# Two gate-bias steps on VectorE, gated products in channel pairs, and two banks summed from the products

**Profile.** One profiled execution on the slowest core, in us unless ns is written; L12 is line 12 of the kernel. 1 busy time (PEld: TensorE's weight loads), 2 busy tenths in 40 slices (PEclk: granted clock), 3 DMA queues, 4 the chain that ended last, 5 costly groups with the idle time before them and its releaser, 6 DMA issues.

```text
span 144.2 us, 2376 instructions
## 1 busy us (share of the span) xinstructions
PE 110.6 (77%) x800; PEld 93.4 (65%) x800; DVE 109.1 (76%) x204; ACT 88.9 (62%) x180; POOL 109.8 (76%) x115
## 2 busy tenths in 40 slices
PE   0462996779999699999762599458999699899920
PEld 0342995427776698899751599424777499799910
DVE  0586269979999279785799547988999918969593
ACT  3010279998988887446343038998899988463400
POOL 4972988779999999199960672859999998749960
PEclk9999999599999999999999659999999999999996
DMA  4999002779000000000000000586500000002434
GB/s 118 360 347 398 24 0 61 180 158 193 0 0 7 0 0 0 0 5 0 0 0 0 0 5 0 120 182 151 129 2 5 2 0 0 5 0 110 181 140 151
DMA packets 20695, 10.93 MB, mean 76 GB/s; under 512 B 17323, under 2 KB 17579, under 8 KB 20684
## 3 DMA queue, kind: packets, MB, share of 16 engines
q1 hardware_dynamic: 20352, 10.49, 25.5%
q10 hardware_dynamic: 332, 0.30, 0.8%
HBM read 4.50 MB, written 2.10 MB: 46 GB/s over the span
## 4 chain that ended last, share of the span: by engine, by line
POOL 34%; DVE 23%; PE 14%; issue 10%; ACT 9%; DMA 4%; SPq 2%; POOLq 0%; DVEq 0%
POOL gb L317 12%; POOL zt L335 9%; POOL xa L323 8%; PE ps L413 7%; DVE ps L736 5%; DVE ss L666 5%; DMA xt<-in_xc 4%; POOL zn L342 4%; DVE zn L675 4%; PE ps L427 4%; DVE bn L641 3%; ACT sig L552 2%; ACT hl L546 2%; SPq L249 2%; DVE xa L742 2%
## 5 line engine op out<-in xcount | busy, mean ns | idle before, releaser
L427 PE MATMUL ps<-w_pair,zt 128*128 128x320 f16 x256 | 38.0, 306 | 7.5 <-DMA zt<-hl 4.2
L427 PEld LDWEIGHTS ps<-w_pair,zt 128*128 128x128 f16 x256 | 24.8, 99 | 20.5 <-issue 10.8
L685 DVE TENSOR_TENSOR ab<-ps,sig 128x256 f32<-128x256 f32 x64 | 34.7, 608 | 2.1 <-ACT sig L552 2.0
L552 ACT ACTIVATE sig<-ps 128x384 f32<-128x384 f32 x64 | 30.7, 492 | 3.4 <-PE ps L427 0.8
L306 POOL TENSOR_TENSOR hl<-zn,hl 128x496 f16<-128x496 f32 x16 | 17.9, 1132 | 8.5 <-ACT hl L546 8.5
L413 PE MATMUL ps<-cst,y 128*128 128x128 f32 x128 | 20.0, 334 | 3.4 <-DVE y L661 3.4
L413 PEld LDWEIGHTS ps<-cst,y 128*128 128x128 f32 x128 | 19.7, 248 | 3.5 <-issue 1.8
L342 POOL TENSOR_TENSOR zn<-sig,zt 128x512 f32<-128x512 f32 x16 | 16.4, 1048 | 6.8 <-DVE zt L726 6.0
L323 POOL TENSOR_TENSOR xa<-xa,gb 128x512 f32<-128x512 f32 x16 | 20.4, 1274 | 1.3
L317 POOL TENSOR_TENSOR gb<-sig,b_out 128x512 f32<-128x512 f32 x16 | 20.4, 1274 | 0.0
L482 PE MATMUL ps<-w_out,zn 128*128 128x128 f32 x128 | 17.0, 277 | 0.1
(11 more groups left out here) (67 smaller groups left out, 146.7 us busy)
## 6 DMA issues: line engine op xcount, KB each, us to landing
xt<-in_xc SPq DMA_DIRECT2D x8, 256.0 KB, 5.3
xa<-in_x SPq DMA_DIRECT2D x8, 256.0 KB, 6.8
out<-xa SPq DMA_DIRECT2D x8, 256.0 KB, 2.0
zt<-hl SPq DMA_TRANSPOSE x16, 2.8
cst<-in_consts ACTq DMA_DIRECT2D x1, 131.0 KB, 4.2
raw<-in_weights ACTq DMA_DIRECT2D x1, 100.0 KB
cst<-in_consts ACTq DMA_DIRECT2D x1, 64.0 KB, 4.8
```

The costliest lines, as they stand in the source:

```text
L427: mm = nc.tensor.matmul(ps[:, pj_bank(g) + i, 0:2 * PROJ], zt[:, p // 2, :], w_pair[:, L, part].rearrange("r b w -> r (b w)"), start=(part ...
L552: nc.scalar.activation(sig[:, p[0]:p[-1] + 1, :].rearrange("q (n b) w -> q n b w", b=2), src[:, :, :, 0:GATES], ACT.Sigmoid).then_inc(s_si ...
L685: nc.vector.tensor_tensor(dst, src[:, :, :, GATES:PROJ], gate, ALU.mult).then_inc(s_ab, 1)
```

**Starting point.**

| what | value |
|---|---|
| median of three runs | 145.46 us (144.83 to 146.14) |
| the profiled execution's own time | 145.98 us |
| its span in the trace | 144.2 us |
| VectorE busy | 109.1 us (76%), 204 instructions |
| TensorE matmuls busy | 110.6 us (77%), 800 instructions |
| ScalarE busy | 88.9 us (62%), 180 instructions |
| GpSimd busy | 109.8 us (76%), 115 instructions |
| gate stage of layer 0 and of layer 1 | about 30 to 48 us, 97 to 115 us |
| contraction | 48 to 61 us, 115 to 128 us |
| output stage | 61 to 78 us, 128 to 142 us |

**Task.**

```python
def layer(z, ...):                      # z = group-normalized x
    zn = layer_norm(z, ln_in_g, ln_in_b)
    a = sigmoid(zn @ W_ag + b_ag) * (zn @ W_ap + b_ap)
    b = sigmoid(zn @ W_bg + b_bg) * (zn @ W_bp + b_bp)
    g = sigmoid(zn @ W_g + b_g)
    tri = einsum('...ikc,...jkc->...ijc', a, b)
    return g * (layer_norm(tri, ln_out_g, ln_out_b) @ W_z + b_z)

x = x + layer(group_norm(x), layer 0 weights)
x = x + layer(group_norm(x), layer 1 weights)
```

**Patch.** Four things change together.

- The last two bias steps go from GpSimd to VectorE, which does step 6 after group 28 and step 7 after group 31, in the gate stage of each layer.
- The two columns of a matmul start 256 elements apart in a bank (160 before). `ab` is stored with two channels side by side, and VectorE's product walks channel pair, column, channel of the pair.
- TensorE's plain sum of the last two banks multiplies the products `ab` again and accumulates, in place of multiplying the copies with the identity; it no longer waits for the copies.
- The copy of bank 4 goes from VectorE to ScalarE.

```diff
-COPY_DVE = (2, 4, 6)
+COPY_DVE = (2, 6)
-BIAS_FIRST, BIAS_REST = 7, 3
+BIAS_DVE = 2
+BIAS_POOL = STEPS - BIAS_DVE
...
-        ab = sb("ab", [N, VALUES, N])
+        ab = sb("ab", [N, VALUES // 2, N, 2])
...
-                for k in range(BIAS_FIRST):
+                for k in range(BIAS_POOL):
                     gated_bias(L, k)
                 for e in range(1, PLAIN_POOL + 1):
                     add_banks(L, e)
                 for k in range(STEPS):
                     gate_scale(L, k)
-                    if k == BIAS_REST:
-                        for rest in range(BIAS_FIRST, STEPS):
-                            gated_bias(L, rest)
...
+            def channel(c):
+                return ab[:, c // 2, :, c % 2]
...
-                    mm = nc.tensor.matmul(ps[:, e, N * i:N * (i + 1)], ab[:, C + c, :], ab[:, c, :], start=True, stop=True)
+                    mm = nc.tensor.matmul(ps[:, e, N * i:N * (i + 1)], channel(C + c), channel(c), start=True, stop=True)
...
+                pe.wait_ge(s_tri_sq, E_BANKS * L + 1)
                 for e in PLAIN_PE:
-                    for i in range(CE):
-                        at = BANK * e + N * i
-                        nc.tensor.matmul(ps[:, PLAIN_BANK, 0:N], ident, tri[:, at:at + N],
-                                         start=(e == PLAIN_PE[0] and i == 0), stop=False)
+                    for c in range(CE * e, CE * (e + 1)):
+                        nc.tensor.matmul(ps[:, PLAIN_BANK, 0:N], channel(C + c), channel(c),
+                                         start=(c == CE * PLAIN_PE[0]), stop=False)
...
-                src = ps[:, pj_bank(g):pj_bank(g) + PAIRS, 0:2 * PROJ].rearrange("q n (b w) -> q n b w", b=2)
-                gate = sig[:, p[0]:p[-1] + 1, 0:VALUES].rearrange("q (n b) w -> q n b w", b=2)
-                dst = ab[:, :, g::GROUPS].rearrange("q w (n b) -> q n b w", b=2)
-                nc.vector.tensor_tensor(dst, src[:, :, :, GATES:PROJ], gate, ALU.mult).then_inc(s_ab, 1)
+                src = ps[:, pj_bank(g):pj_bank(g) + PAIRS, :].rearrange("q n (b w) -> q (n b) w", w=PJ_STEP)
+                src = src[:, :, GATES:PROJ].rearrange("q p (v t) -> q v p t", t=2)
+                gate = sig[:, p[0]:p[-1] + 1, 0:VALUES].rearrange("q p (v t) -> q v p t", t=2)
+                nc.vector.tensor_tensor(ab[:, :, g::GROUPS, :], src, gate, ALU.mult).then_inc(s_ab, 1)
+
+            def gated_bias(L, k):
+
+                if k == BIAS_POOL:
+                    dve.wait_ge(s_w, 4 * (L + 1))
+                n = BIAS_DVE * L + k - BIAS_POOL
+                if n >= 1:
+                    dve.wait_ge(s_xb_dve, n)
+                nc.vector.tensor_tensor(gb_dve[:, :, :], sig[:, step_ps(k), 2 * C:GATES],
+                                        b_out[:, L, :].unsqueeze(1).to_broadcast([N, P1, C]), ALU.mult).then_inc(s_gb_dve, 1)
+                dve.wait_ge(s_gb_dve, n + 1)
+                if L == 0:
+                    dve.wait_ge(s_load_xa[k], 16)
+                nc.vector.tensor_tensor(xa_step(k), xa_step(k), gb_dve[:, :, :].rearrange("q (b g) c -> q b (g c)", b=B),
+                                        ALU.add).then_inc(s_xb_dve, 1)
...
                 for g in range(GROUPS):
                     gated(L, g)
+                    for k in range(BIAS_POOL, STEPS):
+                        if g == min(last_group(k) + 1, GROUPS - 1):
+                            gated_bias(L, k)
```

More of the change, by code:

```diff
@@ L49 @@
 P1 = PG * B
+PJ_STEP = BANK // 2
 D_BUFS = 6
@@ L155, in build @@
         sig = sb("sig", [N, N, GATES])
-        ab = sb("ab", [N, VALUES, N])
+        ab = sb("ab", [N, VALUES // 2, N, 2])
         gb = sb("gb", [N, 2, P1, C])
+        gb_dve = sb("gb_dve", [N, P1, C])
         tri = y[:, :]
@@ L217, in build @@
         s_gb, s_xb = sem("s_gb"), sem("s_xb")
+        s_gb_dve, s_xb_dve = sem("s_gb_dve"), sem("s_xb_dve")
         s_tri, s_tri_copy, s_tri_copy_dve, s_tri_sq = sem("s_tri"), sem("s_tri_copy"), sem("s_tri_copy_dve"), sem("s_tri_sq")
@@ L313, in gated_bias @@
                 pool.wait_ge(s_sig, GROUPS * L + last_group(k) + 1)
-                n = STEPS * L + k
+                n = BIAS_POOL * L + k
                 if n >= 2:
@@ L347, in residual @@
                 pool.wait_ge(s_upd, STEPS * L + k + 1)
-                pool.wait_ge(s_xb, STEPS * L + k + 1)
+                pool.wait_ge(s_xb, BIAS_POOL * L + k + 1)
                 nc.gpsimd.tensor_tensor(xa_step(k), xa_step(k), upd[:, k % UPD_BUFS, :].rearrange("j (b w) -> j b w", b=B),
@@ L426, in project @@
                     for part in range(2):
-                        mm = nc.tensor.matmul(ps[:, pj_bank(g) + i, 0:2 * PROJ], zt[:, p // 2, :],
-                                              w_pair[:, L, part].rearrange("r b w -> r (b w)"),
+                        out_pair = ps[:, pj_bank(g) + i, :].rearrange("q (b w) -> q b w", b=2)[:, :, 0:PROJ]
+                        mm = nc.tensor.matmul(out_pair, zt[:, p // 2, :], w_pair[:, L, part],
                                               start=(part == 0), stop=(part == 1))
                 mm.then_inc(s_pj, 1)
+            def channel(c):
+                return ab[:, c // 2, :, c % 2]
             def einsum(L, e):
@@ L550, in gates @@
                 p = group_ps(g)
-                src = ps[:, pj_bank(g):pj_bank(g) + PAIRS, 0:2 * PROJ].rearrange("q n (b w) -> q n b w", b=2)
-                nc.scalar.activation(sig[:, p[0]:p[-1] + 1, :].rearrange("q (n b) w -> q n b w", b=2),
-                                     src[:, :, :, 0:GATES], ACT.Sigmoid).then_inc(s_sig, 1)
+                src = ps[:, pj_bank(g):pj_bank(g) + PAIRS, :].rearrange("q n (b w) -> q (n b) w", w=PJ_STEP)
+                nc.scalar.activation(sig[:, p[0]:p[-1] + 1, :], src[:, :, 0:GATES], ACT.Sigmoid).then_inc(s_sig, 1)
             def tri_copy(L, e):
@@ L613, in _ @@
                 tri_square(L, 3)
+                tri_copy(L, 4)
                 tri_copy(L, 5)
@@ L616, in _ @@
                 tri_square(L, 5)
+                tri_square(L, 6)
                 tri_copy(L, 7)
-                tri_square(L, 6)
                 tri_square(L, 7)
@@ L700, in tri_sums @@
                 add_squares(L, 1)
-                tri_copy(L, 4)
                 add_squares(L, 2)
@@ L740, in residual @@
                 dve.wait_ge(s_upd, STEPS * L + k + 1)
-                dve.wait_ge(s_xb, STEPS * L + k + 1)
+                if k < BIAS_POOL:
+                    dve.wait_ge(s_xb, BIAS_POOL * L + k + 1)
+                else:
+                    dve.wait_ge(s_xb_dve, BIAS_DVE * L + k - BIAS_POOL + 1)
                 nc.vector.tensor_tensor(xa_step(k), xa_step(k),
```

**Estimate beforehand.** VectorE and TensorE were taken to run level in the gate stage, with VectorE idling in the output stage. 3.2 us gained less 1.6 lost took 145.46 to about 143.9, leaning to 143.7 us, range 142.0 to 145.6.

**After the run.** Slower: a run takes 3.3% more time than it did.

The changed kernel took 150.12 us (median of four runs, 149.83 to 150.92) where the kernel before took 145.8 us (median of four, 144.83 to 147.17): a ratio of 1.033, with a 95% interval of 1.025 to 1.040. It is slower by some 4.3 us, outside the predicted range. The spans of the two profiled executions, 149.1 and 144.2 us, differ by 4.9 us.

A forecast was written before the change was run, and what follows sets the result against it.

The forecast's parts named there:

- The gain in the output stage: Output stage: VectorE's idle time before its fifth product goes, 1.7 us in layer 0 and 1.5 in layer 1, 3.2 together.
- The product got cheaper: Gate stage: a VectorE product of 256 columns falls from 608 ns to about 480, as channel pairs scatter writes less.
- TensorE's pace: Gate stage: caps what the stage gains from cheaper products at some 0.2 us.
- the price of the moved work: Gate stage: two VectorE bias operations, about 0.7 us each, delay the contraction up to 1.4 us, about 0.8 after cheaper products.
- GpSimd's lighter load: Ahead of the bank sums: buys nothing, as GpSimd's first sum started right when ScalarE's second copy ended.
- the direct sums of the last two banks: After the contraction: as many TensorE matmuls as before, ending before GpSimd's sums, so no gain.
- the fourth copy: ScalarE: one more copy fits beside the same wait; no time was put on it.
- Walking pairs a kilobyte apart: VectorE's products: 0.70 us each, adding 10 us over 64 groups, ending near 152.5; slower by over 1% had chance 0.12.

**Why the prediction was wrong.**

The main cause of the loss is that VectorE's two bias operations ahead of the last three products run against GpSimd's own bias step. They took 1.78 and 1.63 us instead of 0.68 and 0.69, the contraction started 2.4 us later in each layer, TensorE idled 3.77 us each time, and the contraction then ran in part at half its clock. With GpSimd's last bias step held back until VectorE was done with the first of its own, and nothing else changed, the kernel took 142.04 us instead of 150.12.

**The gain in the output stage was right, and a little small.** It was put at 3.2 us (1.7 and 1.5), from the idle time ahead of VectorE's fifth product. It is 1.98 us in layer 0 and 1.60 in layer 1. With GpSimd held back, or both bias steps behind the last product, it was 1.5 us in layer 0 (the stage took 18.25 and 18.22 us, 19.70 before).

**The product got cheaper, by more than was forecast.** The scattered writes were held to be the excess of 608 ns over 426, and pairs were to bring it to about 480; with two channels side by side a product takes 424 ns. The pairs changed how the product reads as well as how it writes, so that the writes alone were the excess is not shown. The whole gate stage gained only 0.35 us by it (17.67 us from the first product to the first contraction matmul with the bias left on GpSimd, 18.02 before), as TensorE's pace caps it: 104 of its projection matmuls took 14.29 us before and after. The forecast said 0.2.

**The step that failed is the price of the moved work.** The two bias steps were to delay the contraction by 0.8 us a layer. The prediction took "about 0.7 us each, as its other 128x512 operations" from rows in which one operand is in PSUM. The bias operations read both from SBUF, `sig` and `b_out`, then `xa` and `gb_dve`, and beside each of them GpSimd was reading SBUF too. VectorE's operation then ended 0.55 us after GpSimd's, both times; alone the same operations took 0.7 us. That GpSimd's work is the cause is shown, by holding it back; that it takes two SBUF operands to be hit fits all the rows here, but no run changed the operands alone. The Trainium skill says this in "SBUF — State Buffer", section "Who interferes with whom": a VectorE instruction with two SBUF inputs contends with a GpSimd instruction that reads SBUF, and the later one waits for the other. The trace agrees in the main: the first operation took 1.78 us, where a full wait for GpSimd's end and then its own 0.68 us would make 1.91. The products, which read one operand from PSUM, took 424 ns on average with GpSimd at work through most of the stage. The same section of the Trainium skill says that a VectorE instruction with at most one SBUF input does not contend with GpSimd, outside certain fast modes, and the 424 ns agree. With 3.4 us for the two operations in place of 1.4, and the prediction's own 0.6 us off for the cheaper products, the forecast delay would have been 2.8 us a layer instead of 0.8 (2.4 was measured); over two layers that alone outweighs the 3.6 us of the output stages. With the overlap taken away the delay against the kernel before was 0.34 us in layer 0 (18.36 us against 18.02), less than forecast.

**A second term was missing: the clock.** TensorE had no matmul for 3.77 us, and from 50.5 to about 56 us the granted clock was 0.50, the lower of its two levels, 1.2 GHz. The contraction stage grew by 2.25 us in layer 0 and 1.34 in layer 1. Filling the idle time with 24 unused matmuls a layer kept the clock at 1.00 and took 3.5 us off (146.59 us), although the contraction began as late as in the changed kernel. In the kernel before the idle time at this place was 1.21 us and the clock stayed up. The Trainium skill, in "TensorE: Matmul & The Clock Gate", section "What's actually happening", puts it so: "the default state is throttled, and activity releases the throttle". The trace agrees: 0.50 after the idle time, and 1.00 again from about 56 us, with the contraction matmuls running since 50.52.

**GpSimd's lighter load brings nothing ahead of the sums: right.** It had 6.09 us to spare there in layer 0, because the contraction was late. The prediction took the first sum of the kernel before to be held by ScalarE's second copy, which ended at 50.87. GpSimd's own bias addition started at 49.72 and took 1.27 us, so it held the sum as much:

```profile
49.72 1.27 POOL L323 TENSOR_TENSOR xa<-xa,gb 128x512 f32<-128x512 f32 x1
```

Even so, nothing came of taking two steps off it. With both of them on VectorE behind the last product, and the contraction started as early (17.67 us after the first product), the contraction stage took 13.37 us; with the bias whole on GpSimd it took 13.34. The first sum then began 0.3 us sooner, but took 1.63 us instead of 1.28 beside VectorE's bias operation.

Nothing was predicted from the direct sums of the last two banks and from the fourth copy, and both together with the channel pairs changed nothing that can be measured (145.53 us against 145.89).

**The way to slower that was named was another one.** Walking pairs a kilobyte apart was the strongest rival, at 152.5 us; the product got cheaper instead. The kernel became slower for another reason.

In sum: 3.6 us were gained in the output stages and about 8 us were lost in the gate stages and contractions, nearly all to the two operations that ran against GpSimd; of those 8 some 3.5 were the clock.

**What to carry to other kernels.**

Before work is moved to VectorE, see where each operand lies and what GpSimd does at that moment: a price read from rows with a PSUM operand doesn't hold for an operation with two SBUF operands beside a working GpSimd. Place such work where nobody waits for it, or let the other engine wait; here some 8 us hung on one wait, or on placing two operations behind three others. And when a change makes TensorE wait, price the matmuls behind the wait at the lower clock too: 3.77 us of idle time cost up to 2.25 us more in the stage that followed.

**What the runs showed that was not expected.**

GpSimd loses by the overlap as well: its bias addition beside VectorE's first operation took 1.59 us, and 1.27 with VectorE on its products. It reads as if the two engines took turns for two rounds.

The contraction matmuls became slightly slower with the channels in pairs, at the full clock too: 64 of them took 7.81 us in each of the four experiments and 7.41 before. As the four share the layout of `ab`, it is the likely cause, but no run changed it alone. The whole contraction stage took 13.0 us with GpSimd held back, and 12.9 before, so little of it shows.

The same idle time of 3.77 us cost different amounts: behind it the contraction matmuls took 10.24 us in layer 0 and 9.34 in layer 1. In layer 0 the clock fell while TensorE was still idle. In layer 1 of the kernel after it was 1.00 through the idle time, and fell only when the contraction had begun:

```profile
116.80:120.50 3.70, 0.00 (x0) 0.00 (x0) 3.67 (x6) 1.96 (x3) 2.03 (x2) 1.00 0.00 0
120.50:122.00 1.50, 1.49 (x8) 1.49 (x9) 1.25 (x2) 0.00 (x0) 0.00 (x0) 0.61 0.00 0
...
124.00:125.00 1.00, 1.00 (x10) 1.00 (x9) 0.00 (x0) 0.88 (x2) 0.23 (x1) 0.87 0.00 0
125.00:126.00 1.00, 1.00 (x11) 1.00 (x10) 0.82 (x2) 0.30 (x1) 1.00 (x1) 1.00 0.00 0
```

It was low there to between 124 and 125 us, so for some 3.4 us of the contraction instead of 5.5.
